# Attention mask in a small vision transformer: product of identity and mask on TensorE, or an addition on VectorE

**Profiler page.** The page is one execution under the profiler, slowest core; times in us unless marked ns, Lnnn a source line. Parts: engine busy times, 40 slices in busy tenths (PEclk is TensorE's granted clock), DMA queues, the critical chain, the costliest instruction groups (busy, mean ns, idle before and its releaser), DMA issues.

```text
span 485.7 us, 10079 instructions
## 1 busy us (share of the span) xinstructions
PE 422.8 (87%) x3150; PEld 387.5 (80%) x3150; DVE 248.8 (51%) x818; ACT 214.1 (44%) x556; POOL 155.9 (32%) x149
## 2 busy tenths in 40 slices
PE   1779999999999999999999999843999999999910
PEld 1668889997889998888998888833999999999910
DVE  3771574742474742474742566472454555554553
ACT  2356653425653425663524655610354344445300
POOL 4123031210031310031310163644066236655474
PEclk9979999999999999999999999975899999999985
DMA  7999931000020000001240010034527835421245
GB/s 186 354 367 370 343 117 28 3 2 0 27 71 27 0 0 0 0 23 29 93 166 1 1 37 20 2 118 152 195 68 250 282 130 191 154 81 65 80 133 162
DMA packets 37483, 52.54 MB, mean 108 GB/s; under 512 B 4246, under 2 KB 30623, under 8 KB 37308
## 3 DMA queue, kind: packets, MB, share of 16 engines
q1 hardware_dynamic: 26392, 32.38, 19.8%
q0 software_dynamic: 6448, 15.19, 9.9%
q10 hardware_dynamic: 4612, 4.59, 3.0%
HBM read 30.37 MB, written 21.75 MB: 107 GB/s over the span
## 4 chain that ended last, share of the span: by engine, by line
PE 65%; issue 12%; DVE 6%; ACT 5%; DMA 5%; POOL 4%; SPq 1%; ACTq 1%; POOLq 0%; DVEq 0%
PE bank L970 15%; PE bank L972 13%; PE bank L971 13%; PE bank L1075 8%; PE bank L1099 5%; PE bank L1086 3%; PE bank L1070 2%; DMA X<-in_x_dram 2%; POOL raws L796 2%; PE bank L1204 2%; PE bank L1111 1%; PE bank L979 1%; ACT PP L880 1%; DMA xs<-Xs 1%; ACT Wph L919 1%
## 5 line engine op out<-in xcount | busy, mean ns | idle before, releaser
L1536 DVE TENSOR_REDUCE rowmax<-bank 114x4 f32<-114x456 f32 (+1 forms) x48 | 27.6, 576 | 57.3 <-PE bank L1075 55.5
L713 POOL DMA_INDIRECT Xs<-xn,pos_i x24 | 27.1, 1127 | 91.1 <-DVE pos_i L1382 85.0
L880 ACT ACTIVATE PP<-bank,nmax 114x114 f32<-114x114 f32 (+1 forms) x192 | 50.5, 356 | 7.0 <-DVE nmax L1540 7.0
L1075 PEld LDWEIGHTS bank<-KT,QT 64*114 64x114 f32 (+1 forms) x384 | 37.8, 165 | 10.7 <-issue 10.7
L1075 PE MATMUL bank<-KT,QT 64*114 64x114 f32 (+1 forms) x384 | 45.8, 259 | 0.0
L730 POOL TENSOR_TENSOR Wgl<-raws,Wgh 128x1024 fp32r<-128x1024 f32 x8 | 19.1, 2393 | 74.9 <-ACT Wgh L919 54.1
L1099 PE MATMUL bank<-V,PP 114*114 114x65 f32 (+1 forms) x384 | 40.7, 249 | 0.0
L1099 PEld LDWEIGHTS bank<-V,PP 114*114 114x114 f32 (+1 forms) x384 | 38.3, 169 | 0.0
L1639 DVE SCALAR_TENSOR_TENSOR bank<-bank,bcols,gact 128x384 f32<-128x384 f32 x36 | 22.5, 625 | 29.2 <-ACT gact L934 16.1
L869 ACT ACTIVATE V<-bank 114x512 f32<-114x512 f32 (+1 forms) x24 | 14.3, 597 | 46.4 <-PE bank L972 46.3
L939 ACT ACTIVATE hTh<-bank 128x384 fp32r<-128x384 f32 x36 | 17.7, 492 | 32.6 <-DVE bank L1639 32.6
(11 more groups left out here) (238 smaller groups left out, 1268.9 us busy)
## 6 DMA issues: line engine op xcount, KB each, us to landing
Xs<-zero SPq DMA_DIRECT2D x1, 12288.0 KB, 40.3
X<-in_x_dram SPq DMA_DIRECT2D x24, 144.0 KB
xs<-Xs SPq DMA_DIRECT2D x9, 384.0 KB, 3.1
Xs<-ysb ACTq DMA_DIRECT2D x9, 384.0 KB, 3.9
raws<-in_L_ffn_W_gate_dram POOLq DMA_DIRECT2D x6, 512.0 KB, 5.5
raws<-in_L_ffn_W_up_dram POOLq DMA_DIRECT2D x6, 512.0 KB, 6.5
raws<-in_L_ffn_W_out_dram POOLq DMA_DIRECT2D x6, 512.0 KB, 8.4
H<-out_dram SPq DMA_DIRECT2D x1, 1152.0 KB, 5.6
```

The lines of the kernel that those rows point to most:

```text
L713: pool.indirect_dma_start(out=Xs, out_offset=bass.IndirectOffsetOnAxis(ap=pos_i[0:NS[s], k, s:s + 1], axis=0), in_=xn2[0:NS[s], s, :], in_ ...
L880: ins = act.activation(Pr[0:n, r, h * n:(h + 1) * n], T.bank_of(("S", i))[0:n, h * n:(h + 1) * n], ACT.Exp, bias=nmax[0:n, r, h:h + 1], sc ...
L1075: ins = pe.matmul(dst[0:n, h * n:(h + 1) * n], QT[r, half * 4 + h, t], KT[r, half * 4 + h, t], start=False, stop=(h == 3))
L1536: dve.tensor_reduce(rowmax[0:n, r, :], T.bank_of(use)[0:n, 0:4 * n].rearrange("p (h k) -> p h k", h=4), AX.X, ALU.max).then_inc(s_rm, 1)
```

**Starting point.**

| | before |
|---|---|
| median of 3 runs | 487.42 us (486.84 to 488.76) |
| profiled execution | 487.47 us, span 485.7 us |
| TensorE matmul (PE) | 422.8 us busy, 87% |
| VectorE (DVE) | 248.8 us, 51% |
| ScalarE (ACT) | 214.1 us, 44% |
| GpSimd (POOL) | 155.9 us, 32% |
| L1536 row maxima | x48, 27.6 us busy, mean 576 ns |
| L1075 scores | x384, 45.8 us busy, mean 259 ns |
| L880 exponentials | x192, 50.5 us busy, mean 356 ns |

**Reference program.**

```python
q = (x @ w_q).reshape(bs, n, h, hd)          # k and v alike
q = q * scale
k = k * scale
dot = jnp.einsum('bqhd,bkhd->bhqk', q, k)
causal = jnp.tril(jnp.ones((n, n), dtype=bool))
dot = jnp.where(causal, dot, -jnp.inf)
att = jax.nn.softmax(dot, axis=-1)
out = jnp.einsum('bhqk,bkhd->bqhd', att, v).reshape(bs, n, h * hd)
return out @ w_u + b_u

h = tok(x)                                   # patch embedding, class tokens
h = h + attn(layernorm(h))
h = h + ffn(layernorm(h))                    # 8 experts, 2 of them for each token
```

**Change tried.** VectorE adds the mask to the scores, in place in their bank, before it takes the row maxima, and waits for the addition by a new semaphore. TensorE's product of identity and mask is gone, and with it the bf16 identity, the narrow copy of the mask and their setup on GpSimd. Each of the four heads' products now starts and ends its own accumulation.

```diff
@@ setup on GpSimd (the counts of s_set are adjusted)
-            pool.memset(identb[:], 0.0).then_inc(s_set, 1)
...
-            pool.affine_select(out=identb[:], in_=identb[:], compare_op=ALU.not_equal, fill=1.0, base=0,
-                               pattern=[[-1, BM]], channel_multiplier=1).then_inc(s_set, 1)
...
-            pool.tensor_copy(mask2[:], mask[:, :, 0:NS[2]]).then_inc(s_set, 1)
@@ scores, TensorE
                 mm_free(pe, T, g, use)
-                m = mask if s < 2 else mask2
-                pe.matmul(dst[0:n, 0:4 * n], identb[0:n, 0:n], m[0:n].rearrange("p h k -> p (h k)"),
-                          start=True, stop=False)
                 t = slice(AT[s], AT[s] + n)
                 r = slice(par * HD, par * HD + HD)
                 for h in range(4):
                     ins = pe.matmul(dst[0:n, h * n:(h + 1) * n], QT[r, half * 4 + h, t], KT[r, half * 4 + h, t],
-                                    start=False, stop=(h == 3))
+                                    start=True, stop=True)
                 ins.then_inc(s_mm, 1)
@@ step "S", VectorE
                         mm_full(dve, T, g, use)
+                        sc = T.bank_of(use)[0:n, 0:4 * n].rearrange("p (h k) -> p h k", h=4)
+                        dve.tensor_tensor(sc, sc, mask[0:n, :, 0:n], ALU.add).then_inc(s_msk, 1)
+                        dve.wait_ge(s_msk, g * NQ + i + 1)
                         if i >= 3:
                             mm_done(dve, T, g, ("S", i - 3))
-                        dve.tensor_reduce(rowmax[0:n, r, :],
-                                          T.bank_of(use)[0:n, 0:4 * n].rearrange("p (h k) -> p h k", h=4),
-                                          AX.X, ALU.max).then_inc(s_rm, 1)
+                        dve.tensor_reduce(rowmax[0:n, r, :], sc, AX.X, ALU.max).then_inc(s_rm, 1)
```

More of the change, by code:

```diff
@@ L158, in vit_tower @@
         mask = a("mask", [BM, 4, BM], BF16)
-        mask2 = a("mask2", [BM, 4, NS[2]], BF16)
-        identb = a("identb", [BM, BM], BF16)
         rowmax = a("rowmax", [BM, 3, 4])
@@ L245, in vit_tower @@
         s_exp = sem("s_exp")
+        s_msk = sem("s_msk")
         s_mmdve = sem("s_mmdve")
@@ L680, in _ @@
             pool.memset(before[:], 1.0).then_inc(s_set, 1)
-            pool.wait_ge(s_set, 5)
+            pool.wait_ge(s_set, 4)
             pool.affine_select(out=ident[:], in_=ident[:], compare_op=ALU.not_equal, fill=1.0, base=0,
                                pattern=[[-1, P]], channel_multiplier=1).then_inc(s_set, 1)
-            pool.affine_select(out=identb[:], in_=identb[:], compare_op=ALU.not_equal, fill=1.0, base=0,
-                               pattern=[[-1, BM]], channel_multiplier=1).then_inc(s_set, 1)
             pool.affine_select(out=H[:, 0, 0:P], in_=H[:, 0, 0:P], compare_op=ALU.is_gt, fill=0.0, base=0,
@@ L695, in _ @@
             for h in range(4):
-                pool.wait_ge(s_set, 10 + h)
+                pool.wait_ge(s_set, 8 + h)
                 mh = mask[:, h, :].rearrange("p (j k) -> p j k", k=TOK)
@@ L699, in _ @@
                                    pattern=[[TOK, 3], [0, TOK]], channel_multiplier=-1).then_inc(s_set, 1)
-            pool.wait_ge(s_set, 14)
-            pool.tensor_copy(mask2[:], mask[:, :, 0:NS[2]]).then_inc(s_set, 1)
             pool.dma_start(bu[:], b_u.rearrange("(a e) -> a e", a=1).broadcast_to([BM, EMB])).then_inc(s_bu, 16)
@@ L963, in _ @@
             pe.sem_inc(s_bT, 1)
-            pe.wait_ge(s_set, 15)
+            pe.wait_ge(s_set, 12)
             pe.wait_ge(s_dset, NDSET)
@@ L1282, in _ @@
             dve.wait_ge(s_dset, NDSET)
-            dve.wait_ge(s_set, 8)
+            dve.wait_ge(s_set, 6)
             dve.tensor_copy(lower[:], H[:, 0, 0:P]).then_inc(s_lower, 1)
```

**Estimate beforehand.** The prediction took TensorE to bound attention: 487.4 us, less 13.3 for the removed products, plus 2.4 given back for VectorE's additions, made 476.5 us, range 472.5 to 482.

**Outcome.** New time over old: 1.0241, so slower.

The kernel became slower: 498.54 us median (497.88 to 501.05) against 487.13 us for the kernel before in the same runs, ratio 1.0241, 95% interval 1.0193 to 1.0288.

A forecast was written before the change was run, and what follows sets the result against it.

The forecast's parts named there:

- TensorE bounds attention, and work taken off it shows: Attention, 40 to 316 us: TensorE sets the pace and seldom waits, so work taken off it leaves the time nearly in full.
- Each product is worth 0.30 us: TensorE's queue ahead of the scores: 32 wide products at 0.30 us and 16 narrow at 0.23 us save 13.3 us.
- An addition takes VectorE 0.66 us, 29 us in all: VectorE, between scores and exponentials: 48 additions, wide ones some 0.66 us, narrow about 0.5, 29 us in all.
- The addition is mostly hidden: Exponentials are transposed two steps after the scores, hiding most addition time; 0.6 us a turn, 2.4 us in all, given back.
- the tight place at 214 to 224 us: Dense steps where VectorE has hardly a gap: three additions push 2 us of lag onto OTl, O and KT/QT banks.
- The other side of the forecast: Dense steps: VectorE's lag isn't caught up, each addition shows in full, 29 us for 13, time 503 us; slower 0.06.

**Why the prediction was wrong.**

The forecast was 476.5 us, 13.3 us off TensorE and 2.4 us given back; the kernel took 498.5 us against 487.1. The main cause is VectorE's lag in the dense steps of each turn, those where it also picks experts and prepares the next group's patches (steps 2 to 7; step t holds the scores of unit t). TensorE has to wait for that lag, and its clock falls at some of the waits. With additions in units 2 to 6 alone (20 of 48) the kernel took 496.6 us, with additions in units 0, 1, 8 and 9 alone (16 of 48) 483.5 us, against 486.7 us before.

- **TensorE bounds attention, and work taken off it shows.** Right. With product and addition both left out, a turn took 71.1 us instead of 73.1, and the kernel 479.8 us against 486.2. Among the largest waits of before I had passed over those for ScalarE's KT, 1.7 and 1.4 us in all; they are the same in the changed kernel, so nothing hangs on them.

- **Each product is worth 0.30 us, the time from its start to the scores' start.** The size was wrong: 0.17 us, 2.0 us a turn and 8.1 us in the four turns instead of 13.3. From the projection ahead to the scores it is 0.46 us with the product and 0.24 us without; a product starts 0.14 us behind a projection, but the scores start only 0.24 us behind one, and I had taken that for the same. At unit 7, where TensorE waits for VectorE once the product is gone, nothing is saved.

- **An addition takes VectorE 0.66 us, 29 us in all.** Right: 0.63 us each in the wide form, the next step 0.67 us after, 28.0 us busy. This agrees with the Trainium skill, "VectorE: DVE Perf Modes", section "Why PSUM operands drop a tier", by which an fp32 operand in PSUM keeps VectorE at its plain rate: the bf16 mask made it no faster than the 0.62 us of the fp32 subtraction of the same width.

- **The addition is mostly hidden, since the exponentials are wanted two steps later; 0.6 us a turn is given back.** This is the step that failed. I followed the data from the addition to the exponentials, and that path does have room. But VectorE works in order, and behind the additions stand the subtractions into pTl, the low part of the next group's patches, which free the banks that TensorE's transposes want. Before, the pTl subtraction of step 3 was done at 133.64 us and the transposes of step 4 that take its bank began at 134.34, 0.70 us of room:

```profile
133.34 0.30 DVE L1504 TENSOR_TENSOR pTl<-bank,pTh 128x144 fp32r<-128x144 f32 x1
...
134.34 0.56 PE L1086 MATMUL bank<-ident,PP 114*114 114x114 f32 x4
```

Between the pTl subtractions of steps 1 and 3 VectorE pauses only for 0.2 to 0.4 us at a time, between instructions that depend on each other. So the additions of units 2 and 3 push the later one by their full 2 x 0.67 = 1.34 us: from the end of one to the end of the other it took 5.44 us before (128.20 to 133.64) and 6.80 us after (130.27 to 137.07). TensorE also comes a little sooner. The measured wait is 0.91 us. I had looked for the tight place at 214 to 224 us, which is steps 6 to 8, and the first wait comes ahead of them, in step 4. With that wait filled, more follow at step 6 (1.4 us, pTl) and step 12 (0.8 us, OTl, the low part of the attention output). At the full clock the additions cost 3.7 us a turn (74.8 us with step 4's wait filled by idle transposes, 71.1 us without additions) where I had 0.6, about 11 us in three turns. That alone outweighs the 6 us that the products gave back there. With products kept and additions added, where the clock never fell in attention, the kernel took 495.3 us against 486.2.

- **The clock was not in the sum.** After its waits of 0.91 us in step 4 of the three full turns, and after one of three waits of 0.8 us for OTl, TensorE was granted 0.50 of its clock for 3 to 10 us. The three full turns took 231.7 us, against 213.4 without additions; 18.3 us lost, of which some 11 are waits by the estimate above and the other 7 the clock. Idle transposes put into the wait of step 4 kept the clock at 1.00 there in all three turns. The Trainium skill, "TensorE: Matmul & The Clock Gate", section "A second HAM failure mode: psum-queue depth-cycling", describes short idles between groups of matmuls that make the gate swing and cost throughput. The trace agrees for these waits, yet not for all: with products kept, waits up to 1.0 us left the clock at 1.00, and in one of three waits of 1.4 us the clock fell.

- **The other side of the forecast** had the right cause, a lag that isn't caught up in the dense steps, with a chance of 6% and a price of 29 us for 13. VectorE had a free moment in most steps, so not every addition showed: with the clock at 1.00 and step 4's wait filled, the stretch from unit 0 to 7, whose units 2 to 6 bring five additions, 3.35 us of VectorE, took 2.6 us longer than without additions, and the whole turn with all twelve 3.7 us.

- **The sum by turns.** Against the kernel before, the three full turns took 12.2 us more, the last turn 0.4 us less, the lead-in 0.6 us less and the part behind the last scores 0.4 us more: some 11.7 us, the difference of the spans.

The first idea on the cause, that the one wait at step 4 is the loss, was wrong as well. With VectorE's order changed so that this wait vanished, the kernel took 506.6 us: the lag reached TensorE two steps later as one wait of 2.8 us, and the clock fell for 10 us from within each.

**What to carry to other kernels.**

Before work is moved to an engine that is busy for half the time, look at its timeline in the densest steps, and at everything that it does behind the moved work in its order: here the price was set by the first thing behind it that the pacing engine wants, a bank to be freed, and not by the data that the moved work makes. Place such work by step: here 16 of the 48 additions, put where VectorE has room, made the kernel 0.6% faster, and 20 in the dense steps 2% slower. Filling or moving the one wait here only carried the lag to the next one.

**What the runs showed of the hardware that was not expected.**

Waits of 0.9 us on TensorE, in a stretch that was otherwise full, were followed by 7 to 10 us at half the clock in all three full turns of the changed kernel. The clock fell 0.1 to 1.1 us after the wait's end. With VectorE's order changed it was already at 0.50 while TensorE still stood in its wait of 2.8 us, so there it wasn't the work behind the wait that brought the fall. In the changed kernel itself, waits of 0.8 us for OTl passed at 98 and 176 us and not at 253. Waits of up to 1.0 us, and of 1.4 us twice, passed without a fall in other runs; what decides between the two stayed open. During a fall VectorE caught up, so the next wait vanished (units 6 to 7 took 2.58 us after a fall, 4.02 us without one): part of what the clock costs is the wait that would have come instead.

The last fall of the clock in attention moved between runs (299 us with the idle transposes, 294.5 us with additions in units 2 to 6, where the last turn's scores took 44.1 us instead of 40.7), each 0.3 to 2.1 us after a wait of only 0.5 us.
